# Batch loops of two attention stages: unrolled in the program, or loops of the engines

### What does this kernel compute?

```python
x = x + tanh(g_xattn[0]) * attention0(layernorm(x), ctx)        # 16 heads of 16
x = x + tanh(g_ffn[0])   * slot_ffn(layernorm(x))               # top-8 of 64 slots, GRU
x = x + tanh(g_xattn[1]) * attention1(ctx, layernorm(x))        # 8 heads of 128
x = x + tanh(g_ffn[1])   * int8_ffn(layernorm(x))               # gate, up, down

def attention0(Q, C):
    q, k, v = Q @ Wq + bq, C @ Wk + bk, C @ Wv + bv             # 16 heads, d = 16
    attn = softmax(einsum('bhqd,bhkd->bhqk', q, k) / 4)
    return merge_heads(attn @ v) @ Wo + bo

def attention1(media, latents):
    xn, ln = norm(media, gamma_media, beta_media), norm(latents, gamma_lat, beta_lat)
    q = ln @ Wq + bq
    k, v = split(concat([xn, ln], axis=1) @ Wkv + bkv)          # 512 keys, 8 heads of 128
    attn = softmax(einsum('bhid,bhjd->bhij', q * 128 ** -0.5, k))
    return merge_heads(attn @ v) @ Wo + bo
```

### Which lines change?

The batch loops of both attention stages are taken out of the unrolled program and become loops of the engines themselves (`Fori`), two batches to a pass, with first and last batches left outside. In the first attention batches 2 to 5 are in the loop (two passes), in the second batches 1 to 6 (three passes). The loads of SyncE and the norms of GpSimd get loops too. In a looped batch the batch number is a register, so the semaphore counts and the offsets that depend on it are computed by the engine. `pause` also adds one to a further semaphore after each of its waits.

```diff
--- before.py
+++ after.py
@@ -79,8 +79,7 @@
 def pause(eng, sem, count, passed):
 
     eng.wait_ge(sem, count)
-    if not isinstance(count, int):
-        eng.sem_inc(passed, 1)
+    eng.sem_inc(passed, 1)
 
 
 def flat(ap):
@@ -92,10 +91,13 @@
     return flat(x_sb[:, bass.ds(n * TT, TT), :])
 
 
-def in_turn(batch):
-
-    for b in range(B):
-        batch(b, b % 2, b == 0, b == B - 1)
+def by_twos(eng, batch):
+
+    batch(0, 0, True, False)
+    with eng.Fori(0, (B - 2) // 2) as i:
+        batch(2 * i + 1, 1, False, False)
+        batch(2 * i + 2, 0, False, False)
+    batch(B - 1, 1, False, True)
 
 
 def attention0(nc, a, x_sb, ident, gates, gru, slot, xn1, shared):
@@ -177,10 +179,15 @@
         HALF = 2 * 3 * HP * DMA
 
 
-        def in_order(batch):
-
-            for b in range(B):
-                batch(b, b % 2, done=b > 0, prep=b < B - 2, more=b < B - 1, old=b > 1)
+        def in_order(eng, batch):
+
+            batch(0, 0, done=False, prep=True, more=True, old=False)
+            batch(1, 1, done=True, prep=True, more=True, old=False)
+            with eng.Fori(0, 2) as i:
+                batch(2 * i + 2, 0, done=True, prep=True, more=True, old=True)
+                batch(2 * i + 3, 1, done=True, prep=True, more=True, old=True)
+            batch(B - 2, 0, done=True, prep=False, more=True, old=True)
+            batch(B - 1, 1, done=True, prep=False, more=False, old=True)
 
         K_ROWS = ((0, 0), (2, 0), (1, 1))
         Q_ROWS = ((0, 0), (1, 0), (2, 1))
@@ -261,7 +268,7 @@
             sp.dma_start(wo[:, :, :], a["L0_xattn_Wo"].rearrange("(c p) n -> p c n", p=P)).then_inc(s["load_o"], DMA)
             for name, dst in (("L0_ffn_w1", gru["w1"]), ("L0_ffn_w2", gru["w2"])):
                 sp.dma_start(dst[:, :], a[name]).then_inc(s["next"], DMA)
-            for i in range(2):
+            with sp.Fori(0, 2) as i:
                 load_ctx(2 * i + 3)
                 load_x(2 * i + 3)
                 stacks(2 * i + 2, 0, True)
@@ -355,7 +362,7 @@
                     if g < 6:
                         shift_in(4 * b + g, g % 4, par if g < 4 else 1 - par)
 
-            in_order(batch)
+            in_order(pool, batch)
             for p in range(NPAIR - 1):
                 t4 = slice(4 * p, 4 * p + 4)
                 pool.wait_ge(s["slot_var"], p + 1)
@@ -491,7 +498,7 @@
             nc.scalar.activation(gates[:, :], gates[:, :], ACT.Tanh).then_inc(s["gate"], 1)
             shift_out(0, 0)
             shift_out(0, 1)
-            in_order(batch)
+            in_order(act, batch)
             group_out(B - 1, 1, 3, False)
             weight_out(NTURN - 2)
             weight_out(NTURN - 1)
@@ -736,7 +743,7 @@
             pair_max(4, 2, 4)
             pair_max(5, 2, 5)
             dve.wait_ge(s["gate"], 1)
-            in_order(batch)
+            in_order(dve, batch)
             slot_mean()
             divide(B - 1, 0, out_bank(0))
             divide(B - 1, 1, out_bank(1))
@@ -1008,7 +1015,7 @@
             scores(0, 0, 5)
             pe.wait_ge(s["units"], 2 * HP * DMA)
             pe.wait_ge(s["k_lo"], 2)
-            in_order(batch)
+            in_order(pe, batch)
             group(B - 1, 1, 3)
             weight_turn(NTURN - 2)
             last_turn_out(0)
@@ -1683,7 +1690,7 @@
                 sp.dma_start(dst[:, 0:FT - 1, :], a[name][0:full, :].rearrange("(r p) d -> p r d", p=P)).then_inc(s["next"], DMA)
                 sp.dma_start(dst[0:FR, FT - 1, :], a[name][full:FF, :]).then_inc(s["next"], DMA)
             sp.dma_start(wd_raw[:, :, :], a["L1_ffn_w_down"].rearrange("(c p) n -> p c n", p=P)).then_inc(s["down"], DMA)
-            for n in range(2, B):
+            with sp.Fori(2, B) as n:
                 ctx_batch(n)
             sp.wait_ge(s["next"], 4 * DMA)
 
@@ -1708,7 +1715,7 @@
             for k in range(2):
                 nc.gpsimd.tensor_copy(wb[:, k, 0:FT - 1, :], ffn_w8[k][:, 0:FT - 1, :])
                 nc.gpsimd.tensor_copy(wb[0:FR, k, FT - 1, :], ffn_w8[k][0:FR, FT - 1, :]).then_inc(s["wb"], 1)
-            for m in range(B - 2):
+            with pool.Fori(0, B - 2) as m:
                 kv_norms(m + 2)
                 power(rstd_o, var_eps_o, "var_o", "rstd_o", m + 1)
             power(rstd_o, var_eps_o, "var_o", "rstd_o", B - 1)
@@ -1831,7 +1838,7 @@
             for j in range(1, KT):
                 v_out(0, j, (pK, pQ)[j % 2])
             normed(1, 1)
-            in_turn(batch)
+            by_twos(act, batch)
             out_turned(H1 * B - 1, H1 - 1)
             for i in range(2 * DC):
                 wt_out(i)
@@ -2079,7 +2086,7 @@
             for j in range(2, KT):
                 v_low(0, j, (pK, pQ)[j % 2])
             dve.wait_ge(s["load"], DMA)
-            in_turn(batch)
+            by_twos(dve, batch)
             out_turned_low(H1 * B - 1, H1 - 1)
             for u in range(1, 14):
                 finish(u, B - 1)
@@ -2255,7 +2262,7 @@
             for j in range(1, KT):
                 project_v(0, 0, j, (s["q_lo"], 2) if j == 1 else (s["v_lo"], j - 1), (pK, pQ)[j % 2])
             turn_probs(0, 0)
-            in_turn(batch)
+            by_twos(pe, batch)
             out_project(B - 1, H1 - 1)
             for i in range(2 * DC):
                 turn_w(i)
```

### What does the profiler show before the change?

One profiled execution on the slowest core, in us unless ns is written; L12 is line 12 of the kernel. 1 busy time (PEld: TensorE's weight loads), 2 busy tenths in 40 slices (PEclk: granted clock), 3 DMA queues, 4 the chain that ended last, 5 costly groups with the idle time before them and its releaser, 6 DMA issues. The chain is left out here.

```text
span 868.9 us, 15644 instructions
## 1 busy us (share of the span) xinstructions
PE 800.8 (92%) x5417; PEld 646.1 (74%) x5419; DVE 660.6 (76%) x1511; ACT 591.8 (68%) x1224; POOL 129.3 (15%) x234
## 2 busy tenths in 40 slices
PE   5799999997877999999999999999999999996767
PEld 5577777665545887888888888888888888885223
DVE  5688888885884878877876876876876876765587
ACT  4377767665625777777777777777777777775663
POOL 4333333320000001000000000000000000000546
PEclk9699999999989999999999999999999999999788
DMA  4734443305005000000000000000000000000002
GB/s 130 134 119 143 139 128 108 102 14 159 1 0 167 13 1 1 13 1 1 13 2 1 13 1 1 14 1 2 14 1 1 1 1 1 1 2 0 1 1 97
DMA packets 40301, 33.49 MB, mean 39 GB/s; under 512 B 12624, under 2 KB 38800, under 8 KB 39968
## 3 DMA queue, kind: packets, MB, share of 16 engines
q1 hardware_dynamic: 37728, 31.63, 12.4%
q0 software_dynamic: 2496, 0.87, 0.7%
HBM read 17.46 MB, written 2.10 MB: 23 GB/s over the span
## 5 line engine op out<-in xcount | busy, mean ns | idle before, releaser
L1923 DVE TENSOR_REDUCE c_neg_max<-c_pS 128x1 f32<-128x512 f32 x128 | 88.3, 690 | 62.8 <-PE c_pS L2178 60.7
L1754 ACT ACTIVATE c_probs<-c_pS,c_neg_max 128x512 f32<-128x512 f32 x128 | 88.1, 688 | 58.7 <-DVE c_neg_max L1923 58.7
L566 DVE TENSOR_REDUCE a_neg_max<-a_pS 128x2 f32<-128x512 f32 x128 | 82.4, 687 | 28.4 <-PE a_pS L813 27.8
L1772 ACT ACTIVATE c_probs<-c_probs,c_r_sum 128x512 f32<-128x512 f32 x128 | 92.5, 722 | 3.9 <-DVE c_r_sum L1929 2.7
L410 ACT ACTIVATE a_probsT<-a_pT 128x512 f32<-128x512 f32 x128 | 70.3, 609 | 25.7 <-PE a_pT L826 25.3
L1907 DVE TENSOR_TENSOR c_pT_lo<-c_pT,c_pT_hi 128x512 fp32r<-128x512 f32 x128 | 87.1, 681 | 0.0
L2139 PE MATMUL c_pK<-c_kv,w_hi 128*128 128x512 f32 x256 | 80.6, 396 | 4.6 <-PEq L1591 4.0
L2195 PE MATMUL c_pO<-c_pT_hi,c_v_hi 128*128 128x256 f32 x256 | 77.7, 304 | 4.2 <-DVE c_pT_lo L1907 4.2
L2165 PE MATMUL c_pK<-w_hi,c_kv 128*128 128x512 f32 x248 | 79.3, 401 | 1.9 <-DVE c_k_lo L1891 1.9
L2185 PE MATMUL c_pT<-ident,c_probs 128*128 128x128 f32 x512 | 76.6, 272 | 0.0
L2185 PEld LDWEIGHTS c_pT<-ident,c_probs 128*128 128x128 f32 x512 | 63.4, 140 | 17.3 <-ACT c_probs L1772 0.6
(11 more groups left out here) (399 smaller groups left out, 2044.0 us busy)
## 6 DMA issues: line engine op xcount, KB each, us to landing
a_q_stack<-w_hi SPq DMA_DIRECT2D x94, 64.0 KB, 2.6
a_k_stack<-w_hi SPq DMA_DIRECT2D x48, 64.0 KB, 2.6
c_kv<-w_hi SPq DMA_DIRECT2D x42, 64.0 KB, 2.6
s_ctx<-in_ctx_dram SPq DMA_DIRECT2D x8, 256.0 KB, 3.7
x_sb<-in_x_dram SPq DMA_DIRECT2D x8, 256.0 KB, 4.2
b_raw<-in_L_xattn_Wkv_dram SPq DMA_DIRECT2D x1, 2048.0 KB, 10.8
ctx_in<-in_ctx_dram SPq DMA_DIRECT2D x8, 256.0 KB, 2.7
out_dram<-x_sb SPq DMA_DIRECT2D x8, 256.0 KB, 2.1
```

The source lines that it names most:

```text
L566: nc.vector.tensor_reduce(neg_max[:, r // 2 % 2, :, e, r % 2], pS[:, e, :, :], AX_X, ALU.max, negate=True).then_inc(s["max"], 1)
L1754: nc.scalar.activation(probs[:, u % 2, :], pS[:, u % 2, :], ACT.Exp, bias=neg_max[:, u % 4:u % 4 + 1], accum_out=sums[:, u % 4:u % 4 + 1]) ...
L1772: nc.scalar.mul(probs[:, u % 2, :], probs[:, u % 2, :], r_sum[:, u % 4:u % 4 + 1]).then_inc(s["probs"], 1)
L1923: nc.vector.tensor_reduce(neg_max[:, u % 4:u % 4 + 1], pS[:, u % 2, :], AX_X, ALU.max, negate=True).then_inc(s["max"], 1)
```

### How fast was the old version?

| | |
|---|---|
| time, median of 3 runs | 870.99 us (870.64 to 872.37) |
| profiled execution: its time | 870.99 us |
| profiled execution: its span | 868.9 us |
| instructions | 15644 |
| PE (TensorE matmul) busy | 800.8 us, 92% |
| PEld (TensorE weight load) busy | 646.1 us, 74% |
| DVE (VectorE) busy | 660.6 us, 76% |
| ACT (ScalarE) busy | 591.8 us, 68% |
| POOL (GpSimd) busy | 129.3 us, 15% |

### What was expected?

TensorE was taken to bound both attention stages. To 871 us the prediction added 12 us for TensorE's jumps, 6 us for VectorE and ScalarE and 7 us for register waits: 896 us, range 878 to 930.

### What happened to the run time?

The edit cost 0.92% of the run time.

The kernel with the loops takes 879.62 us (median of 4 runs, 879.12 to 881.76), against 871.41 us (870.64 to 872.37): a ratio of 1.0092, with a 95% interval of 1.0075 to 1.0109. It is slower by 8.2 us, 0.9%, a small difference that is clear of the noise, where 25 us was forecast. The profiled executions are 877.57 us with a span of 875.8 us after, and 870.99 us with a span of 868.9 us before, 6.9 us apart.

A forecast was written before the change was run, and what follows sets the result against it.

The forecast's parts named there:

- The side: Whole kernel: slower than before, chance 0.90; within 0.2% 0.06, faster 0.04.
- What bounds the kernel: Both attention stages: TensorE, busy 85.3 of 90 and 60.0 of 60 us; time lost only where it stops or starves.
- The price of one jump in idle time: TensorE's jumps in both attention stages: body start fetched anew, 2.4 us each, as a small transfer takes to land.
- The number of such jumps: TensorE: one jump back in the first attention, two in the second, two loop exits; 5 x 2.4 = 12 us.
- Half as much again for VectorE and ScalarE, 6 us: Their loop jumps, at other moments than TensorE's and with some slack: half of TensorE's 12 us added, 6 us.
- Register work, 7 us: Waits comparing with registers, second attention: 670 x 51 ns = 34 us if exposed; a fifth counted, 7 us, first stage included.

### Why was the prediction wrong: every term of the sum was too large, and one cost was missing?

The main cause of the slower time is that TensorE's loop in the second attention jumps back twice to code that it no longer holds: each such branch takes 3.6 to 3.7 us, and with the loop 25 code packets are moved in that stage, with it unrolled 20. With that loop alone put into the kernel before, the time was 879.15 us beside 871.82 us, a ratio of 1.0075 of the 1.0092 of the whole change. The side was right, slower; the size was wrong, 25 us forecast and 8.2 us measured.

- **What bounds the kernel: right.** The second attention keeps TensorE at work for 60.0 of 60 us in the stretch that was read, and there a stop of TensorE is a loss for good. The whole loss, 8.4 us, was between the first and last output transposes of that stage.
- **The price of one jump in idle time: the number was right, in part by luck.** It was put at 2.4 us, the time in which a small transfer lands, all of it exposed, since the start of the body has to be fetched. Measured: 2.25 and 2.42 us of idle. But the branch itself takes 3.6 and 3.7 us, half as long again as was assumed, and the matmuls already queued, 1.7 us of them at the first jump, cover the rest. The Trainium skill, "Runtime: NRT & Kernel Launch", section "Instruction fetch mechanics", says that a taken branch whose target lies outside the two code pages held at the moment has to wait until the target's page is fetched. The trace agrees on the wait, with 3,579 and 3,749 ns against 83 ns where the branch isn't taken. It doesn't bear out the two pages, of 256 instructions each by the same section, for TensorE: a body of 1,340 instructions jumped back in at most 226 ns, and the measurement decides.
- **The number of such jumps: this step failed.** The sum had five, for 12 us: one in the first attention, two in the second, and the two exits. An exit is a branch that isn't taken, 76 to 83 ns. The jump in the first attention took 248 ns, as its body of about 890 instructions is still held; between 113 and 152 us the kernel after moved no packet of TensorE's code queue, where the kernel before moved 3. Two jumps were left, 4.7 us. That a body "of several packets" must be fetched anew was assumed; bodies of 900 and 1,340 instructions were not, and one of about 1,790 was.
- **The clock behind a jump: missed.** After each idle the granted clock fell to 0.58 and 0.53 over the next 3.5 us, which is 3.1 us more for both. Two jumps thus cost 7.8 us by the trace, and 7.3 us by the time of the kernel with that loop alone: 3.7 to 3.9 us each, not 2.4. With the loop cut to one jump, and all other loops kept, the kernel took 875.81 us beside 871.82 us.
- **Half as much again for VectorE and ScalarE, 6 us: this step failed too.** With TensorE's second loop unrolled and all others kept, the kernel took 873.07 us beside 870.97 us, so all of them, the first attention's included, cost 1 to 3 us. ScalarE does wait at its jumps for its next instruction, 2.1 us at the longest, and its slack in the stage takes most of that. The prediction had these engines jump at other moments than TensorE; they jump 0.3 and 0.6 us after it, so that in the kernel with all loops most of their wait falls into TensorE's own, and 0.3 us behind the loops' exit is all that the matmuls show of it.
- **Register work, 7 us: this step failed as well; it costs nothing that can be seen.** The price of 51 ns was that of a semaphore instruction, and these aren't new: TensorE executes 345 of them in the helper `wait` before and 337 after. New are some 210 register operations in the second attention, 7.1 us laid end to end. In the first pass of that loop, which has them but no jump ahead of it, the matmuls start 0.55 us earlier than in the kernel before at 360 us and 0.56 us earlier at 477 us: none of it reaches them, where a fifth of the waits was counted as exposed.

Put together: three of five jumps too many (7.3 us), register work that isn't felt (7 us), and some 5 us too much for the other engines (beside TensorE's one loop all else adds 8.2 - 7.3 = 0.9 us), less 3.1 us for the clock that was left out. That is about 16 of the 16.8 us between forecast and measurement.

What stays open is part of the 1.6 to 2.1 us that remain when TensorE takes no jump back in the second attention. Matmul for matmul the trace of the kernel with that loop unrolled shows 1.3 us of it, at 482, 612 and 742 us, each time behind the end of a pass of the other engines' loops. That ScalarE's late instruction is the reason is not shown: no run undid ScalarE's loop alone.

### What carries over to other kernels?

Cost a loop of an engine by its taken jumps, and ask of each whether the target is still held and whether that engine is the one that bounds the stage; then the price is the wait that its queue doesn't cover, plus what the clock does after it. On this chip and kernel a body of TensorE of up to 1,340 instructions jumped back in under 0.25 us, and one of 1,790 cost 3.7 to 3.9 us a jump. The register operations of TensorE's loop cost nothing while it worked behind a full queue. And look in the trace whether a variant still has what it is meant to keep: in a loop of a single pass the register operations had been replaced by constants.

### What did the runs show of the hardware?

- TensorE's branch that jumps back takes 208 to 248 ns with the target held and 3.4 to 3.8 us without; one that isn't taken takes 67 to 83 ns. The Trainium skill, "Advanced Engine Details and Errata", section "Control Flow Timing", has a compare and branch at about 108 ns. The measurements lie on both sides of that figure, and they decide.
- An idle of 2.0 to 2.4 us in a stage at full clock was followed by a granted clock near the lower level; a 512-column pair of matmuls took 1.05 us where it took 0.62 us.
- What a branch's record shows differs between engines: ScalarE's jumps have records of 40 to 50 ns, and its next instruction came 2.1 us late all the same, put down to issue. The records of the branches alone would have hidden it.
- A looped body doesn't save code traffic once it is too long: 25 packets between 346 and 742 us with two jumps, against 20 in the kernel with that loop unrolled.
